# Deformable sampling and gate of a four-block image kernel: image built ahead on TensorE, position weights on ScalarE, one fused operation per pair in the last stage

**Profiler page.** The page is one execution under the profiler, slowest core; times in us unless marked ns, Lnnn a source line. Parts: engine busy times, 40 slices in busy tenths (PEclk is TensorE's granted clock), DMA queues, the critical chain, the costliest instruction groups (busy, mean ns, idle before and its releaser), DMA issues. The chain is left out here.

```text
span 4775.7 us, 79671 instructions
## 1 busy us (share of the span) xinstructions
PE 3510.8 (74%) x31576; PEld 1447.0 (30%) x31576; DVE 3476.3 (73%) x4520; ACT 1124.9 (24%) x1967; POOL 1765.2 (37%) x1084
## 2 busy tenths in 40 slices
PE   4989999999989999989899999999996510000013
PEld 2433333333334343334333333433342100000000
DVE  3959686877878786969596867778785037777768
ACT  1322323232314141323223232313141210101112
POOL 2616253444435352526262534444330052133013
PEclk9999999999999999999999999999998555555555
DMA  1020202122020202020202021120202640000037
GB/s 51 21 51 22 52 19 55 29 42 44 29 43 32 53 20 52 21 52 21 51 22 52 20 54 32 40 45 22 35 24 46 101 76 8 10 12 15 1 150 291
DMA packets 148495, 216.94 MB, mean 45 GB/s; under 512 B 92972, under 2 KB 130348, under 8 KB 141196
## 3 DMA queue, kind: packets, MB, share of 16 engines
q1 hardware_dynamic: 132332, 147.84, 13.4%
q10 hardware_dynamic: 15648, 62.79, 6.3%
HBM read 72.24 MB, written 60.87 MB: 28 GB/s over the span
## 5 line engine op out<-in xcount | busy, mean ns | idle before, releaser
L1034 DVE TENSOR_TENSOR prods<-pb,windows 128x896 f32<-128x896 f32 x1792 | 1833.6, 1081 | 123.6 <-PE pb L1269 113.2
L1291 PE MATMUL po<-prods,w 64*64 64x448 f32 x14784 | 1748.0, 542 | 12.2 <-ACT taken L764 7.4
L1269 PE MATMUL pb<-parts,sel_p 64*64 64x448 bf16 x7168 | 794.2, 371 | 59.0 <-DVE prods L1034 55.5
L1291 PEld LDWEIGHTS po<-prods,w 64*64 64x64 f32 x14784 | 642.4, 134 | 334.2 <-issue 143.8
L628 POOL TENSOR_SCALAR x_bin<-x_in,bin_s,bin_t 64x784 bf16<-64x784 f32 x240 | 715.0, 2979 | 46.7 <-issue 46.7
L1625 PE MATMUL pt<-ident,ends 128*4 128x128 f32 x10 | 3.7, 373 | 701.0 <-DVE ends L1666 701.0
L1269 PEld LDWEIGHTS pb<-parts,sel_p 64*64 64x64 bf16 x7168 | 233.7, 106 | 877.5 <-DVE prods L1034 711.6
L764 ACT ACTIVATE taken<-po 64x448 f32<-64x448 f32 x224 | 120.4, 538 | 1066.5 <-PE po L1291 1065.2
L1364 PE MATMUL po<-prods,wdyn 128*64 128x448 f32 x1792 | 353.9, 545 | 13.5 <-DVE x_cur L979 6.8
L637 POOL TENSOR_TENSOR rest<-hat 64x448 f32<-64x448 f32 x112 | 127.3, 1136 | 529.3 <-ACT hat L723 529.3
L607 POOL TENSOR_TENSOR rstd<-var_eps,neg_half 128x1 f32<-128x1 f32 (+1 forms) x49 | 29.2, 597 | 763.4 <-DVE var_eps L895 760.6
(11 more groups left out here) (158 smaller groups left out, 4191.2 us busy)
## 6 DMA issues: line engine op xcount, KB each, us to landing
x_in<-in_x SPq DMA_DIRECT2D x112, 224.0 KB, 2.8
x_scratch<-x_cur SPq DMA_DIRECT2D x16, 1568.0 KB, 5.1
x<-x_scratch SPq DMA_DIRECT2D x16, 1568.0 KB, 10.1
out<-y ACTq DMA_DIRECT2D x16, 1568.0 KB, 9.9
prods<-windows ACTq DMA_DIRECT2D x128, 97.5 KB, 6.1
prods<-windows SPq DMA_DIRECT2D x128, 97.5 KB, 6.7
parts<-high SPq DMA_DIRECT2D x448, 14.0 KB, 1.8
parts<-mid SPq DMA_DIRECT2D x448, 14.0 KB, 1.8
```

Of the source, the lines that this page charges most:

```text
L1034: v.tensor_tensor(duo_slots(c, t).rearrange("p h (r c) -> p h r c", c=W), pb2[(i * BC + c * NDUO + t) % 2][:, :, 0:CH] .rearrange("p h (r ...
L1269: last = mm(bank(i, n, place(t, half))[s * C:(s + 1) * C, :], sel_p[rows_of, 8 * s + t % 8, :], parts[number % 2][rows_of, t // 8, :], sta ...
L1291: last = mm(po[s != half][half * C:(half + 1) * C, 0:CH], w1[rows_of, k, :], at_q, start=q == half, stop=q == NGROUPS - 1)
```

**Timings so far.**

| what | us |
|---|---|
| time, median of 3 runs | 4782.56 (4780.79 to 4785.02) |
| the profiled execution: its own time | 4777.51 |
| the profiled execution: its span | 4775.7 |
| offset convolution: first matmuls start, last ones start | 3729.41, 3829.94 |
| sampling: memset of the image starts, first window products start | 3852.65, 3954.50 |
| sampling: last gate part starts | 4598.39 |
| gate stage: first VectorE product starts, last sum starts | 4617.68, 4765.11 |
| granted clock of TensorE from 3720 to the end | 0.50 |
| DMA in 4600 to 4700: share of 16 engines, GB/s | 0.85, 328 |

**Task.**

```python
def _forward(x, w_off, b_off, w_def, b_def, gamma, beta):      # x is _gn(x) of the block's input
    catmap = jnp.concatenate([jnp.max(x, 1, keepdims=True), jnp.mean(x, 1, keepdims=True)], axis=1)
    off = conv3x3(catmap, w_off) + b_off[None, :, None, None]
    dy, dx = off.reshape(B, 9, 2, H, W)[:, :, 0], off.reshape(B, 9, 2, H, W)[:, :, 1]
    py = ys + ki - 1.0 + dy
    px = xs + kj - 1.0 + dx
    vals = _bilinear_gather(catmap, py, px)                     # zero outside the map
    conv = jnp.einsum('bckhw,ock->bohw', vals, w_def.reshape(1, 2, 9)) + b_def[None, :, None, None]
    bnout = (conv - mu) * jax.lax.rsqrt(var + 1e-05)            # over batch, height and width
    w = jax.nn.sigmoid(bnout * gamma + beta)
    return x * w
# last block: x = x + _forward(_gn(x), ...)
```

**Change tried.** The offset convolution's shifted copies become one long piece for each map, 58 columns wide with two unused ones, which the matmul skips. The tap's own shift is added into the offsets. In `sampling` the image of the next tap is formed on TensorE by two f32 products with diagonal weights, in 13 chunks, while VectorE works on the tap at hand; ScalarE brings 50 rows over, VectorE copies 48. ScalarE makes the hat weights with Abs and Relu, and GpSimd holds both axes in three operations. One VectorE operation multiplies all columns of a row. The bodies of five are now two, of three and of four columns; a range over four columns or six rows goes through loops that run up to 28 column blocks and 113 rows and test each. In `apply_gate` ScalarE makes 1 + gate x scale, VectorE makes (x3 - mean) x factor, ScalarE adds the mean back; x3 of the first three pairs is loaded once the last tap no longer needs the maps. GpSimd takes no part in that stage, and its loops are unrolled.

```diff
@@ -175,16 +175,26 @@
 MW = W + 2
...
-WX, WY = 5, 6
+WX, WY = 4, 6
+TWICE = 3
...
+REACH = 2 * H + 1
+NBX = REACH // WX + 1
 RELS = H - SROWS
 TAPS = 9
-COLUMN_ORDER = [1, 5, 2, 4, 3]
 RROWS = 2 * H - SROWS
+GATE_DEPTH, EARLY_X3 = 4, 3
+LATE = 6
+EARLY_ROWS = RROWS - LATE * ROWS
+PITCH = 2 * W + WX
+TOP = H - RELS
+ORIGIN = W
+IMG = ORIGIN + (2 * H + SROWS) * PITCH
...
-        sampling(nc, a, cat_dram, off_dram, gate_dram, ident, pairs)
-        apply_gate(nc, a, x3_dram, gate_dram, norm3, out, pairs)
+        front = kept("front", [P, 2 * RROWS * MW])
+        s_x = [keep.enter_context(nc.semaphore(f"x3_loaded{n}")) for n in range(GATE_DEPTH)]
+        sampling(nc, a, cat_dram, off_dram, x3_dram, gate_dram, ident, front, s_x, pairs)
+        apply_gate(nc, a, x3_dram, gate_dram, norm3, front, s_x, out, pairs)
...
-                    src = cat_dram[bass.ds(q * QN, QN)].rearrange("n m r c -> (n m) r c")
+                    src = cat_dram[bass.ds(q * QN, QN)].rearrange("n m r c -> (n m) (r c)")
                     for tap in range(9):
-                        dy, dx = tap // 3, tap % 3
-                        sp.dma_start(im[n][tap * 2 * QN:(tap + 1) * 2 * QN, :].rearrange("p (r c) -> p r c", c=W),
-                                     src[:, dy:dy + H, dx:dx + W]).then_inc(s_im[n], 16)
+                        first = tap // 3 * MW + tap % 3
+                        sp.dma_start(im[n][tap * 2 * QN:(tap + 1) * 2 * QN, 0:H * MW - 2],
+                                     src[:, first:first + H * MW - 2]).then_inc(s_im[n], 16)
...
+                nc.scalar.activation(b[:, :], b[:, :], ACT.Identity, bias=place_of[:, :])
...
+        maps = [front[:, m * RROWS * MW:(m + 1) * RROWS * MW] for m in range(2)]
+        image = sb("image", [P, IMG])
...
+        hats = sb("hats", [P, 2, WX + TWICE, SP])
+        late_hats = sb("late_hats", [P, WY - TWICE, SP])
+        part = sb("part", [P, WX, SP])
...
+        first = image[:, ORIGIN + TOP * PITCH:ORIGIN + (TOP + RROWS) * PITCH]
+        centre = first.rearrange("p (r c) -> p r c", c=PITCH)[:, :, 0:W]
...
+                offsets_of(0)
+                sp.wait_ge(s_z, 1)
+                for j in range(STRIPS):
+                    r = RELS - j * SROWS
+                    sp.dma_start(maps[0][j * N:(j + 1) * N, r * MW:(r + H) * MW],
+                                 cat_dram[:, 0, 1:1 + H, :].rearrange("n r c -> n (r c)")).then_inc(s_m, 16)
+                offsets_of(1)
+                offsets_of(2)
+                for k in range(3, TAPS):
+                    sp.wait_ge(s_tap, k - 2)
+                    offsets_of(k)
+                sp.wait_ge(s_im, NCHUNK * (TAPS - 1))
+                sp.wait_ge(s_seam, 1)
+                for n in range(EARLY_X3):
+                    sp.dma_start(front[:, n * HW:(n + 1) * HW], x3_dram[n]).then_inc(s_x[n], 16)
...
+                    here = raw[:, k % 3, :, :].rearrange("p m f -> p (m f)")
+                    nc.gpsimd.tensor_tensor(here, here, base[:, :], ALU.add)
+                    pool.drain()
+                    nc.gpsimd.tensor_scalar(here, here, -1.0, float(H), ALU.max, ALU.min)
+                    pool.drain()
+                    nc.gpsimd.tensor_tensor(here, here, base[:, :], ALU.subtract)
...
+                def chunk(rows, n, bank):
+                    out = pi[:, bank, 0:n * W]
+                    nc.tensor.matmul(out, diag[:, 0, :], strips[0][:, rows, :], start=True, stop=False)
+                    nc.tensor.matmul(out, diag[:, 1, :], strips[1][:, rows, :], start=False, stop=True)\
+                      .then_inc(s_im, 1)
...
+                    pe.wait_ge(s_diag, k)
+                    pe.wait_ge(s_seam, k)
+                    for i, rows in enumerate(chunks):
+                        if i >= LATE:
+                            pe.wait_ge(s_ev, NEARLY * (k - 1) + i - LATE + 1)
+                        chunk(rows, rows.stop - rows.start, i % LATE)
+                        if i == 1:
+                            ends_back(k)
+                    for n in [*range(1, LATE), 0]:
+                        last = max(i for i in range(NEARLY) if i % LATE == n)
+                        pe.wait_ge(s_ev, NEARLY * (k - 1) + last + 1)
+                        r = EARLY_ROWS + n * ROWS
+                        chunk(slice(r, r + ROWS), ROWS, n)
...
+                def tap_weights(k):
                     for m in range(2):
+                        last = nc.scalar.activation(diag[:, m, :], ident[:, :], ACT.Copy,
+                                                    scale=gvec[:, k + 9 * m:k + 9 * m + 1])
+                    last.then_inc(s_diag, 1)
+                def hats_at(here, k, m, low, count):
+                    for n in range(count):
+                        nc.scalar.activation(here[:, n, :], raw[:, k % 3, m, :], ACT.Abs, scale=-1.0,
+                                             bias=rtab[:, bass.ds(low + n, 1)])
+                    act.drain()
+                    nc.scalar.activation(here, here, ACT.Relu, scale=-1.0, bias=one[:, :]).then_inc(s_hat, 1)
+                def position_hats(k):
+                    act.wait_ge(s_lim, k + 1)
+                    ylo = act.value_load(lim_i[1:2, 0:1], min_val=RB - H, max_val=RB + H)
+                    xlo = act.value_load(lim_i[3:4, 0:1], min_val=RB - W, max_val=RB + W)
+                    hats_at(hats[:, k % 2, 0:WX, :], k, 1, xlo, WX)
+                    hats_at(hats[:, k % 2, WX:, :], k, 0, ylo, TWICE)
+                    return ylo
+                def last_hats(k, ylo):
+                    hats_at(late_hats[:, :, :], k, 0, ylo + TWICE, WY - TWICE)
+                tap_weights(1)
+                for h in range(2):
+                    r = slice(h * RROWS // 2, (h + 1) * RROWS // 2)
+                    nc.scalar.activation(centre[:, r, :], strips[0][:, r, :], ACT.Copy, scale=gvec[:, 0:1])\
+                        .then_inc(s_half, 1)
+                ylo = position_hats(0)
+                last_hats(0, ylo)
+                for k in range(1, TAPS):
+                    for i, rows in enumerate(chunks):
+                        act.wait_ge(s_im, NCHUNK * (k - 1) + i + 1)
+                        n = (rows.stop - rows.start) * W
+                        nc.scalar.activation(ahead[:, rows.start * W:rows.stop * W], pi[:, i % LATE, 0:n], ACT.Copy)\
+                            .then_inc(s_ev, 1)
+                    ylo = position_hats(k)
+                    act.wait_ge(s_tap, k)
+                    nc.scalar.activation(centre[:, 0:EARLY_ROWS, :],
+                                         ahead[:, :].rearrange("p (r c) -> p r c", c=W), ACT.Copy)\
+                        .then_inc(s_half, 1)
+                    if k + 1 < TAPS:
+                        act.wait_ge(s_im, NCHUNK * k)
+                        tap_weights(k + 1)
+                    last_hats(k, ylo)
...
+                        dve.wait_ge(s_hat, NHAT * k + 1)
+                        limits(k + 2)
+                        dve.wait_ge(s_half, k + 2)
...
+                        def products(y, x0, columns):
+                            corner = held(y, RB - H, top) * PITCH + held(x0, RB - W, top) \
+                                - (RB * PITCH + RB) + (H * PITCH + ORIGIN)
+                            here = image[:, bass.ds(corner, (SROWS - 1) * PITCH + W + columns - 1)]
+                            win = bass.AP(tensor=here.tensor, offset=here.offset,
+                                          ap=[here.ap[0], [1, columns], [PITCH, SROWS], [1, W]])
+                            v.tensor_tensor(part[:, 0:columns, :].rearrange("p m (r c) -> p m r c", c=W), win,
+                                            hat(0, columns).rearrange("p a m (r c) -> p (a m) r c", c=W), ALU.mult)
+                        def row(y, x0, columns, hat_y):
+                            products(y, x0, columns)
...
+                        def rows_of(q, columns):
                             dve.drain()
...
+                            if q == 0 or q == TWICE:
+                                dve.wait_ge(s_hat, NHAT * k + (2 if q == 0 else 3))
+                            row(ylo + q, xlo, columns, hat(WX + q) if q < TWICE else late_hats[:, q - TWICE, :])
+                            if q + 1 < WY:
+                                with dve.If(ylo + (q + 1) <= yhi):
+                                    rows_of(q + 1, columns)
+                        def far_row(y, x0):
+                            e = [hats[:, bass.ds(odd, 1), WX + n, :] for n in range(3)]
+                            clamp(e[0], 0, held(y, RB - H, top) - 1)
+                            clamp(e[1], 0, held(y, RB - H, top))
                             dve.drain()
...
+                            v.scalar_tensor_tensor(e[2], e[0], 1.0, e[1], ALU.add, ALU.subtract)
+                            dve.drain()
+                            row(y, x0, WX, e[2])
+                            dve.drain()
```

(141 more changed lines are left out.)

225 lines of the change are left out of this document (90 added, 135 removed).

**After the run.** The edit saved 4.3% of the run time.

The kernel takes 4576.35 us (median of 4 runs, 4574.65 to 4582.93) against 4781.99 us, a ratio of 0.957 with a 95% interval of 0.9555 to 0.9585. The profiled execution took 4582.93 us, its span is 4581.2 us, 194.5 less than before.

| stretch, us | before | after | change | forecast |
|---|---|---|---|---|
| up to the memset of the image (offset convolution) | 3852.65 | 3838.39 | -14.3 | -35 |
| memset to first window product | 101.9 | 54.1 | -47.8 | -45 |
| eight gaps, last row of a tap to first product of the next | 290.5 | 110.6 | -179.9 | -160 |
| rows of the nine taps | 342.5 | 307.9 | -34.6 | -70 |
| hats, three far rows and loops of the tap of five columns | 0 | 118.7 | +118.7 | +85 |

A forecast was written before the change was run, and what follows sets the result against it. Everything touched runs in series after the three large blocks, with sampling bound by VectorE. Terms of -35, -45, -160, -70, +85, +25 and -25 summed to -225 us, so 4560 us, range 4490 to 4660.

The forecast's parts named there:

- eight gaps: VectorE between two taps: copy of some 3 us, fewer bodies to jump over, about 20 of 40 us kept: -160 us.
- The tap of five columns: Sampling loops: three further rows of about 12 us, ten of hats, about 140 tests at some 0.3 us: +85 us.
- The feared case: Far loops refetch code, roughly 3 us, twice in each of 140 passes: 800 us more, near 5400; slower had chance 0.07.
- The rows: Sampling, 35 rows: a clamp and a sum go, 1.7 us each row, fused product saves a little: -70 us.
- TensorE: Image chunks: 13 of two matmuls, 1.53 us each, 40 us per tap, a little over what short taps leave: +25 us.
- The offset convolution: Offset convolution: TensorE waits 51 us for row-by-row loads; long pieces should leave only the first load: -35 us.
- The gate stage: Gate stage: ScalarE becomes the limit at about 7.6 us per pair, 122 in all; with early x3: -25 us.
- The start: Sampling, image memset to first window products, 102 us: faster map loads and a shorter memset give -45 us.

**Why the forecast of 4560 us held, and which of its steps did not.**

The main cause of the 206 us is the shorter way of VectorE from the last row of a tap to the first row of the next: eight gaps went from 290.5 to 110.6 us. Three things make it up, for a gap of four columns that went from 40.2 us to 14.9. With the image alone formed after the tap again, such a gap was 8 us longer and the kernel 36 us slower (4612.3 against 4576.4); the eight gaps lost 57 us, and the rows won 21, since GpSimd's operations then ran beside the image and no longer beside the first rows. With the column hats made on VectorE besides, the gap was another 6 us longer and the kernel another 53 slower (4665.5). The rest, about 11 us in this gap and 72 in all eight, no run puts back. It is idle time of VectorE for the most part, 16.3 us in the gap of before and 5.9 with image and hats put back. Two observations say that it is paid for stepping over bodies. The kernel before idled 9.5 to 9.7 us for each tap in which three of its bodies were passed. And two further bodies that no tap enters, put into the changed kernel, raised the idle time in a usual gap by 5.9 us. The forecast had 20 us per gap for all of this, and it was 22.5 in the mean of the eight (36.3 to 13.8).

The Trainium skill's Runtime: NRT & Kernel Launch, section Instruction fetch mechanics, says that a taken branch whose target lies outside the two pages held makes the engine wait for a fetch. The trace agrees as far as it goes: passing over a body of up to six rows idled 2.9 to 3.2 us, a test in the small loop 0.54. Fetches themselves are not seen in any profile here.

**The tap of five columns, forecast +85, came to +118.7.** This is the step that failed most plainly, by the price of a test. The forecast saw from one row of before that one tap needs five columns, so that bodies of four send it into the loops. Three far rows and their hats took 42.9 us, against the 46 forecast. The tests were mis-sized: "about 140 at some 0.3 us" measured 75.8 us. With the loop over rows cut from 113 to 8 passes, which is enough for these data, the kernel took 4521.2 us, 55 less, at 0.54 us per test. The feared case, a refetch of 3 us at each pass, did not come. With a body of five columns, on top of the image formed after the tap, the kernel fell from 4612.3 to 4535.4: the 118.7 us went, but gaps 26.8 us longer, with a third body in them, and rows 5.8 us longer took a part back. Leaving this tap's work aside, the other stretches are 313 us shorter than before, and not 195.

**The rows, forecast -70, came to -34.6.** "A clamp and a sum go, 1.7 us, and the fused product saves a little", 2 us in each of 35 rows, was sized for undisturbed operations. A row of four columns went from 10.4 to 8.8 us, 1.6 rather than 2; the fused product of 3.43 us replaces four that took 3.63. The larger part of the miss, 24 of 35 us, is a collision that the forecast did not look for. GpSimd holds the next tap's offsets just when VectorE begins its rows. From the timelines of GpSimd and VectorE in the changed kernel:

```profile
4019.17 5.47 POOL L1650 TENSOR_SCALAR raw<-raw 128x1568 f32<-128x1568 f32 x1 [0.16 <-issue]
4024.79 3.51 POOL L1652 TENSOR_TENSOR raw<-raw,base 128x1568 f32<-128x1568 f32 x1
```

```profile
4024.91 5.85 DVE L1847 TENSOR_TENSOR part<-image,hats 128x2352 f32 x1 [1.09 <-issue]
...
4035.34 2.61 DVE L1847 TENSOR_TENSOR part<-image,hats 128x2352 f32 x1 [0.27 <-issue]
```

The product began 0.12 us after GpSimd's operation and took 3.24 us more than the next one: it stood until that operation was over (4028.30 us) and ended 2.46 us later. With the three operations moved to VectorE, every such operation had its short time again, 48.5 us in all, and the rows took 283.6 us and not 307.8; their own 45.6 us there left the total where it was (4575.2). The Trainium skill's SBUF — State Buffer, section Who interferes with whom, says that a VectorE instruction with two inputs in SBUF blocks against a GpSimd one that reads SBUF, for the whole instruction. The trace agrees with it here. It does not for an operation on only four partitions, which takes 0.15 us alone: it began at 4020.33 us under GpSimd's operation of 4019.17 to 4024.64 and took 2.93, so it ended 1.4 us before that operation did, and five others like it also ended 4.1 us after the start of GpSimd's. So a VectorE operation can be held for less than the span that the profile shows for GpSimd's.

**TensorE, forecast +25, cost nothing.** The forecast let 26 matmuls of 1.53 us, the price at half clock, outlast the shortest taps, at 40 us per tap. But the granted clock rose during this work. The windows of the changed kernel (PE, PEld, DVE, ACT and POOL busy, then PEclk, DMA share, GB/s):

```profile
4016.00:4036.00 20.00, 18.90 (x50) 9.04 (x49) 17.40 (x16) 14.21 (x16) 11.99 (x3) 0.93 0.00 0
4036.00:4049.00 13.00, 0.00 (x0) 0.00 (x0) 11.95 (x10) 2.32 (x2) 0.00 (x0) 0.63 0.00 0
```

The first matmuls of a tap start 1.5 to 1.6 us apart, at the level of 1.2 GHz, the later ones 0.75 apart, at that of 2.4 GHz; before the tap's chunks the engine had stood still. The 13 chunks took 22 us, not 40, and even the shortest taps, with three rows of three columns, left that. With the image formed on VectorE again, TensorE had 3.7 us of work between 3850 and 4460 us and the granted clock stayed at 0.50.

**The offset convolution, forecast -35, came to -14.3.** "Long pieces should leave only the first load" charged all 51 us of waiting to the pieces. The first wait is 24.5 us after as it was 25.5 before, and the stage's transfers still moved only 0.10 MB a piece, eight rows at a time. Only the seven later waits shrank, from 25.5 to 12 us in all.

**The gate stage, forecast -25, came to -38.** The forecast named ScalarE as the new limit at 7.6 us a pair, and its 7.1 us held for the first half. From about 4500 us the transfers set the pace:

```profile
4460.00:4500.00 40.00, 20.72 (x38) 3.77 (x38) 19.56 (x11) 40.00 (x46) 0.00 (x0) 0.50 0.99 398
4500.00:4540.00 40.00, 14.20 (x33) 3.62 (x32) 18.07 (x10) 38.79 (x45) 0.00 (x0) 0.50 1.00 415
```

The pairs then follow each other at 8.5 us, with the DMA engines busy all the time. The stage of before ran at 328 GB/s between 4600 and 4700 us. VectorE waited 31.2 us for ScalarE in all, 18.3 of them ahead of the first pair, and took most pairs in 8.7 us without a pause; 4.86 of them went to a sum of 1792 elements that ran beside GpSimd's sum. The fused operation on as many elements takes 2.09 us with GpSimd silent. The 38 us are 8.1 at the start of the stage and 35.9 in the sixteen pairs (152.3 to 116.4), less 5.9 at its end. No run takes single parts of this stage back, so what each of them is worth, the early loads among them, is not shown.

**The start, forecast -45, came to -47.8, but in part by another way.** The forecast gave faster loads of the maps and a shorter memset as the reasons. The memset fell from 20.2 to 12.3 us. The maps were there 21.4 us after their first issue before and 18.6 after, so their loads gave 3 us at most. More came from the order of the loads: the first offsets had been issued behind the maps and now go ahead of them, and VectorE's wait for the first range fell from 28.3 to 6.4 us. The hats made elsewhere shortened the rest, while GpSimd stretched the first image from 7.6 to 13.0 us. That the number fits is luck in part.

Three terms came out slower than forecast, by 21, 35 and 34 us, and three faster, by 20, 25 and 13. They cancelled for the most part. That is luck too: the total is close, while only two of its seven terms, the gaps and the start, are within 13% of their forecast.

**What to carry to other kernels.**

Price a fallback loop by its passes, not by its hits, and look in the trace for how often the data really reach it; one tap in nine did, and cost 119 us. In code with branches, count the bodies that are stepped over: on the engine that sets the time each one is paid for, entered or not. When work leaves the busiest engine, see what then runs at the same moment on the engine beside it, since waits that vanish may have been the shelter of another operation.

**What the runs showed of the hardware.**

- A pass of VectorE's loop with a test that fails took 0.54 us; stepping over a body of up to six rows cost about 3 us of idle time.
- A VectorE operation with two inputs on 128 partitions (2.61 us alone) took 5.85 when it began 0.12 us after a GpSimd operation of 3.51. One on only 4 partitions (0.15 us alone) took 2.93 under a longer GpSimd operation, and ended 1.4 us before that did. With GpSimd silent both had their short times.
- TensorE's granted clock rose to 0.93 while it formed the image chunks of a tap, in a stage where it stayed at 0.50 in the four kernels measured with nothing but a transpose per tap (the kernel before, and the three variants with the image formed after the tap).
- Loads of 13 KB a row, eight rows each, were hardly quicker than the same data in rows of 224 bytes: 16.2 us against 18.6 from the first issue to the first matmul.
